# The last normalisation of a decoder layer, divided differently between ScalarE, VectorE and GpSimd

**Profile.** The page is one execution under the profiler, slowest core; times in us unless marked ns, Lnnn a source line. Parts: engine busy times, 40 slices in busy tenths (PEclk is TensorE's granted clock), DMA queues, the critical chain, the costliest instruction groups (busy, mean ns, idle before and its releaser), DMA issues.

```text
span 1030.9 us, 17052 instructions
## 1 busy us (share of the span) xinstructions
PE 990.6 (96%) x4850; PEld 789.3 (77%) x4850; DVE 635.0 (62%) x2155; ACT 485.3 (47%) x1531; POOL 349.0 (34%) x324
## 2 busy tenths in 40 slices
PE   7999999999799999999999999999988999999996
PEld 5776666666478888888888888888866788888884
DVE  4666767767635455554645555464588776777645
ACT  4447767776734454544545454454554222222313
POOL 1034455554504333242433324243155220222002
PEclk9999999999999999999999999999999999999998
DMA  6840000001214232332423233242132332223002
GB/s 222 254 137 19 21 23 22 21 12 33 71 37 128 72 119 82 89 114 72 127 71 117 81 96 109 70 128 61 40 131 77 123 122 81 81 81 122 0 0 82
DMA packets 78962, 86.29 MB, mean 84 GB/s; under 512 B 4800, under 2 KB 56128, under 8 KB 78912
## 3 DMA queue, kind: packets, MB, share of 16 engines
q1 hardware_dynamic: 78912, 85.70, 26.5%
HBM read 79.39 MB, written 6.29 MB: 83 GB/s over the span
## 4 chain that ended last, share of the span: by engine, by line
PE 83%; DVE 5%; issue 5%; ACT 2%; POOL 2%; DMA 2%; SPq 0%; POOLq 0%; ACTq 0%; DVEq 0%
PE bank L395 22%; PE bank L397 22%; PE bank L396 22%; PE bank L642 5%; PE bank L533 3%; PE bank L652 2%; PE bank L541 2%; POOL prob L1034 2%; PE bank L569 1%; PE bank L567 1%; PE bank L554 1%; DVE prob L1271 1%; DMA wqkv_r<-wqkv_dram 1%; DMA wv_r<-wv_dram 1%; DVE stats L1570 1%
## 5 line engine op out<-in xcount | busy, mean ns | idle before, releaser
L1034 POOL TENSOR_TENSOR prob<-prob,rinv 128x512 f32<-128x512 f32 x128 | 134.1, 1048 | 246.8 <-DVE rinv L1279 246.8
L855 ACT ACTIVATE prob<-prob,nmax 128x128 f32<-128x128 f32 x512 | 198.8, 396 | 1.7 <-DVE nmax L1271 1.7
L1271 DVE CUSTOM_DVE_ANT_0 prob<-bank,consts 128x128 f32<-128x128 f32 x512 | 117.6, 285 | 36.2 <-issue 36.2
L832 ACT ACTIVATE qc<-bank 128x512 f32<-128x512 f32 x64 | 38.3, 599 | 167.1 <-PE bank L397 167.1
L1400 DVE TENSOR_TENSOR pT_l<-bank,pT_h 128x512 fp32r<-128x512 f32 x64 | 44.1, 690 | 116.5 <-ACT pT_h L932 116.5
L395 PE MATMUL bank<-xnT_h,wq_h 128*128 128x512 f32 x256 | 105.8, 413 | 2.1 <-ACT xnT_h L817 1.5
L395 PE MATMUL bank<-wd_h,aT_h 128*128 128x512 f32 x256 | 106.1, 414 | 1.0 <-DVE aT_l L1405 0.5
L397 PE MATMUL bank<-xnT_h,wq_l 128*128 128x512 f32 x256 | 100.5, 393 | 0.0
L397 PE MATMUL bank<-wd_h,aT_l 128*128 128x512 f32 x256 | 100.5, 393 | 0.0
L396 PE MATMUL bank<-xnT_l,wq_h 128*128 128x512 f32 x256 | 100.5, 393 | 0.0
L396 PE MATMUL bank<-wd_l,aT_h 128*128 128x512 f32 x256 | 100.1, 391 | 0.0
(11 more groups left out here) (139 smaller groups left out, 2273.0 us busy)
## 6 DMA issues: line engine op xcount, KB each, us to landing
cw<-fw_dram SPq DMA_DIRECT2D x56, 192.0 KB, 2.7
cm<-fm_dram SPq DMA_DIRECT2D x56, 192.0 KB, 2.7
fw<-fw_dram SPq DMA_DIRECT2D x21, 512.0 KB, 3.5
fm<-fm_dram SPq DMA_DIRECT2D x21, 512.0 KB, 4.3
wq_r<-wq_dram SPq DMA_DIRECT2D x32, 256.0 KB, 2.9
wd_r<-wd_dram SPq DMA_DIRECT2D x32, 256.0 KB, 3.3
v_scratch<-v_st SPq DMA_DIRECT2D x16, 256.0 KB, 3.4
v_r<-v_scratch SPq DMA_DIRECT2D x16, 256.0 KB, 2.8
```

The lines of the kernel that those rows point to most:

```text
L832: act.activation(qc[:, e, bass.ts(h, 512)], bank[i][:, :], ACT.Copy).then_inc(q_copied, 1)
L855: a = act.activation(prob[:, i, e, :], prob[:, i, e, :], ACT.Exp, bias=nmax[:, i, e:e + 1], scale=-1.0, accum_out=rsum[:, i, e:e + 1])
L1034: pool.tensor_tensor(prob[:, i], prob[:, i], bcast(rinv[:, i, :], P, True), ALU.mult)\
L1271: m = dve.tensor_tensor_reduce(prob[:, i, e, :], score_bank[:, bass.ts(e, P)], cmask, -scale, 3.4e38, ALU.add, ALU.min, nmax[:, i, e:e + 1])
```

**Timings so far.**

| what | us |
|---|---|
| median time | 1033.02 |
| the profiled execution's own time | 1032.74 |
| its span | 1030.9 |
| TensorE busy | 990.6 (96%) |
| VectorE busy | 635.0 (62%) |
| ScalarE busy | 485.3 (47%) |
| GpSimd busy | 349.0 (34%) |
| last addition of a product begins | 1024.62 |
| last scaling on ScalarE begins | 1027.71 |

**Task.**

```python
def _layernorm(x, axis=-1, eps=1e-05):
    m = jnp.mean(x, axis=axis, keepdims=True)
    v = jnp.var(x, axis=axis, keepdims=True)
    return (x - m) / jnp.sqrt(v + eps)

x = _layernorm(x + _L0_attn_ref(x, L0_attn_w_qkv, L0_attn_w_o), axis=-1)
x = _layernorm(x + _L0_xattn_ref(x, ctx_4096, ctx_4096, ...), axis=-1)
x = _layernorm(x + _L0_ffn_ref(x, w1, mean_w1, w2, mean_w2, w3, mean_w3), axis=-1)
return x
```

**Patch.** ScalarE takes the statistics of blocks 0, 1 and 2: one pass with a running sum (`Identity`, `accum_out`) for the total, one (`Square` with minus the mean as bias) for the sum of squares; GpSimd turns the total into minus the mean and the squares into `varep`. VectorE keeps the statistics of blocks 3 to 7, and its additions of blocks 0 to 3 now stand directly ahead of block 3's statistics. GpSimd handles each block by itself. ScalarE scales blocks 0 to 5, VectorE blocks 6 and 7. The stores of blocks 6 and 7 are cut into two halves of 64 rows, one on SyncE's queue and one on ScalarE's.

```diff
-            for b in range(NB):
-                sp.wait_ge(ln_done, LN0 + 2 * NB + b + 1)
+            for b in range(6):
+                sp.wait_ge(act_ln, b + 1)
                 sp.dma_start(out_d[b], xs[:, b, :]).then_inc(out_done, 16)
-            sp.wait_ge(out_done, 16 * NB)
+            for b in (6, 7):
+                sp.wait_ge(dve_ln, b - 5)
+                sp.dma_start(out_d[b][0:64, :], xs[0:64, b, :]).then_inc(out_done, 16)
+            sp.wait_ge(out_done, 16 * 10)
...
-            for b in range(NB):
-                act.wait_ge(shift_ready, 2 if b < 4 else 2 * (b - 2))
+            def row_total(b):
+                act.wait_ge(ffn_added, 8 * NP - 8 + b + 1)
+                if b == 0:
+                    act.wait_ge(hf_done, 4 * NP)
+                act.activation(wf[:, b, 0:DM], xs[:, b, :], ACT.Identity, accum_out=total[:, b:b + 1])\
+                   .then_inc(total_ready, 1)
+
+            def row_squares(b):
+                act.wait_ge(mean_ready, b + 1)
+                act.activation(wf[:, b, DM:2 * DM], xs[:, b, :], ACT.Square, bias=total[:, b:b + 1],
+                               accum_out=squares[:, b:b + 1]).then_inc(squares_ready, 1)
+
+            def row_scaled(b):
+                act.wait_ge(last_shift_ready, b + 1)
                 act.activation(xs[:, b, :], xs[:, b, :], ACT.Identity, bias=shift[:, b:b + 1],
-                               scale=rstd[:, b:b + 1]).then_inc(ln_done, 1)
+                               scale=rstd[:, b:b + 1]).then_inc(act_ln, 1)
+
+            row_total(0)
+            row_total(1)
+            row_squares(0)
+            row_total(2)
+            row_squares(1)
+            row_squares(2)
+            for b in range(6):
+                row_scaled(b)
+            for b in (6, 7):
+                act.wait_ge(dve_ln, b - 5)
+                act.dma_start(out_d[b][64:128, :], xs[64:128, b, :]).then_inc(out_done, 16)
...
-            def last_shift(n, b, count):
...
-            deviation(2 * NB, 0, 4)
-            last_shift(0, 0, 4)
-            for t in range(4):
-                deviation(2 * NB + 1 + t, 4 + t)
-                last_shift(1 + t, 4 + t, 1)
+            def row_mean(b):
+                pool.wait_ge(total_ready, b + 1)
+                pool.tensor_scalar(total[:, b:b + 1], total[:, b:b + 1], -1.0 / DM, None, ALU.mult)\
+                    .then_inc(mean_ready, 1)
+
+            def row_deviation(b):
+
+                if b < 3:
+                    pool.wait_ge(squares_ready, b + 1)
+                    pool.tensor_scalar(varep[:, b:b + 1], squares[:, b:b + 1], 1.0 / DM, EPS, ALU.mult, ALU.add)\
+                        .then_inc(last_varep, 1)
+                    pool.wait_ge(last_varep, b + 1)
+                else:
+                    pool.wait_ge(varep_done, 2 * NB + b - 2)
+                pool.tensor_tensor(rstd[:, b:b + 1], varep[:, b:b + 1], cpow, ALU.pow).then_inc(last_rstd, 1)
+
+            def row_shift(b):
+
+                pool.wait_ge(last_rstd, b + 1)
+                if b >= 3:
+                    pool.tensor_scalar(total[:, b:b + 1], moments[:, b, 0:1], -1.0, None, ALU.mult)\
+                        .then_inc(mean_ready, 1)
+                pool.wait_ge(mean_ready, b + 1)
+                pool.tensor_tensor(shift[:, b:b + 1], total[:, b:b + 1], rstd[:, b:b + 1], ALU.mult)\
+                    .then_inc(last_shift_ready, 1)
+
+            row_mean(0)
+            row_mean(1)
+            row_mean(2)
+            for b in range(6):
+                row_deviation(b)
+                row_shift(b)
+            row_deviation(6)
+            row_deviation(7)
...
-                for t in range(4):
-                    ffn_add(p, 0, t)
+                if not last:
+                    for t in range(4):
+                        ffn_add(p, 0, t)
...
-            for b in range(4):
-                last_stats(b, 2 * NB + b)
-            dve.wait_ge(moments_done, 2 * NB + 4)
-            dve.tensor_scalar(varep[:, 0:4], moments[:, 0:4, 1], EPS, None, ALU.add).then_inc(varep_done, 1)
+            def last_varep_of(b, n):
+                last_stats(b, n)
+                dve.wait_ge(moments_done, n + 1)
+                dve.tensor_scalar(varep[:, b:b + 1], moments[:, b, 1:2], EPS, None, ALU.add).then_inc(varep_done, 1)
+
+            def row_scaled(b):
+                dve.wait_ge(last_rstd, b + 1)
+                dve.tensor_scalar(xs[:, b, :], xs[:, b, :], moments[:, b, 0:1], rstd[:, b:b + 1], ALU.subtract,
+                                  ALU.mult).then_inc(dve_ln, 1)
+
             for t in range(4):
-                b = 4 + t
+                ffn_add(NP - 1, 0, t)
+            last_varep_of(3, 2 * NB)
+            for t in range(4):
                 ffn_add(NP - 1, 1, t)
-                last_stats(b, 2 * NB + b)
-                dve.wait_ge(moments_done, 2 * NB + b + 1)
-                dve.tensor_scalar(varep[:, b:b + 1], moments[:, b, 1:2], EPS, None, ALU.add).then_inc(varep_done, 1)
+                last_varep_of(4 + t, 2 * NB + 1 + t)
+            row_scaled(6)
+            row_scaled(7)
```

More of the change, by code:

```diff
@@ L93, in decoder_layer @@
         shift = sb("shift", [P, NB])
+        total = sb("total", [P, NB])
+        squares = sb("squares", [P, NB])
         nmax = sb("nmax", [P, 4, NE])
@@ L222, in decoder_layer @@
         shift_ready = sem("shift_ready")
+        total_ready, mean_ready, squares_ready = sem("total_ready"), sem("mean_ready"), sem("squares_ready")
+        last_varep, last_rstd, last_shift_ready = sem("last_varep"), sem("last_rstd"), sem("last_shift_ready")
+        act_ln, dve_ln = sem("act_ln"), sem("dve_ln")
         xnT_turned, xnT_h_ready, xnT_l_ready = sem("xnT_turned"), sem("xnT_h_ready"), sem("xnT_l_ready")
```

**Effect.** The kernel needs nearly the same time, 0.23% less.

The changed kernel took 1030.7 us (median of 20 runs, 1028.67 to 1032.47) against 1032.73 us of the kernel before (median of 20, 1031.25 to 1035.25). The medians differ by 2.0 us. The ratio is 0.9977, 95% interval 0.9968 to 0.9985: faster by 0.23%. Ratios here are taken from the means of the executions, so they differ a little from the quotient of two medians. One of the 17 executions of the kernel before that stand against the experiments was slow (1674.33 us, granted clock 0.558) and is in no ratio. The span of the profiled execution fell from 1030.9 to 1028.9 us.

What follows compares the result with a forecast made beforehand. TensorE bounds up to its last product, then GpSimd the tail: last scaling near 1027.0, store near 1029.3, 1.6 us less than 1030.9 or a little more, so about 1031.3 us, range 1029.9 to 1032.9; within 0.3%: 0.85.

Steps and rivals of the forecast that it cites:

- the additions of blocks 4 to 7 start some 2.3 us earlier: VectorE in the tail: three of four leading statistics go, about 0.8 us each, so these additions start near 1017.1.
- GpSimd would bind: Tail: GpSimd starts at 1017.3, six chains end near 1025.0, two powers near 1026.4, block 7's scaling near 1027.0.
- The prediction's other branch: Tail, if VectorE's list set the end: last epsilon near 1024.1, two 0.54 us scalings, 2.4 us store, end near 1027.6.
- The term that was mis-sized: the store: Behind the last scaling: 2.4 us of store to the end of the span, as in the kernel before.
- The strongest way to the slower side: Blocks 6 and 7: scalings moved to VectorE take 2.6 us instead of 0.54, 4.1 us more, giving 1035.4 us.

**Why the prediction was right or wrong.**

The predicted 1031.3 us and the measured 1030.7 lie close, and both say a little faster. But two terms of the sum were mis-sized in opposite directions, and the step that named the bottleneck failed. Block 7's last scaling came 1.6 us earlier than forecast, and the stores behind it took 1.1 us more than forecast; that the total came within 0.6 us is in good part luck.

**Main cause, and it was forecast.** The time fell by 2.0 us (ratio 0.9977, 0.9968 to 0.9985) because three of the four statistics that stood in front of block 4's addition on VectorE went to ScalarE, which was idle there. The forecast that the additions of blocks 4 to 7 start some 2.3 us earlier measured 2.25 us (from block 3's addition to block 7's, 9.25 us became 7.00). With VectorE scaling blocks 6 and 7 and their stores cut, as in the change, but all statistics left on VectorE, that stretch was 9.26 us and the kernel took 1033.85 us against 1033.09, ratio 1.0001 (0.9989 to 1.0014): the gain goes with the statistics.

**The step that failed: GpSimd would bind.** The prediction let six chains of 1.29 us on GpSimd start after four ScalarE passes of 1.0 us and end the last power near 1026.4. It ended at 1024.81, and GpSimd had stood idle for 0.67 us ahead of it, waiting for VectorE. Three sizes were off. The pass does not take 0.81 plus 0.19 us: a sum pass takes 0.62 and a square pass 0.71 us from start to start. Both are shorter than the 0.81 us scaling that stood for them, and the read of the accumulator (0.19 us) runs beside the end of its pass and the start of the next one; four passes took 2.66 us, not 4.0. Then the chains began at 1016.06, not 1017.3. And the six of them took 6.78 us (1016.06 to 1022.84), 1.13 us each, not 1.29. In a kernel where ScalarE scales every block and GpSimd makes eight full chains, the last scaling ended only 0.63 us later. Block 7's power there still began 0.08 us after its epsilon was added, as in the changed kernel, so GpSimd was not the limit there either.

**VectorE set the end.** The prediction's other branch, in which VectorE's list ends last, was the true one. It put the last epsilon near 1024.1 (it was added by 1023.95) and the end of the last scaling near 1025.2 (measured 1025.40). The second agreement is partly luck: that branch counted two scalings of 0.54 us one behind the other and left out block 7's power. In the trace block 6's scaling runs beside that power, and what follows the epsilon is the power (0.78 us) and one scaling (0.55 us).

**The term that was mis-sized: the store.** The prediction let the span end 2.4 us behind the last scaling, as before, and did not price the cut into halves of 64 rows. It was 3.50 us. With whole stores put back in the changed kernel, the tail was 2.39 us and the kernel took 1029.46 us against 1033.09 (ratio 0.9956, 0.9938 to 0.9973). Over all traces the tail is 2.38 to 2.42 us in three kernels with whole stores from SyncE and 3.50 to 3.76 us in three with halves of 64 rows. The reason is the shape. Halves of 64 rows from one queue alone took 0.56 to 0.60 us to issue (a whole block 0.33) and moved at about 200 GB/s, with the DMA engines about as busy as at the whole store's 340 on average. Halves by columns, over the same two queues at the same moment, were issued in 0.33 and 0.37 us and left a tail of 2.56 us. A whole block from ScalarE's queue left 2.51 us. The Trainium skill, "SBUF — State Buffer", section "Door 1: The DMA port swizzle", states that partitions 0 to 63 reach 8 of the 16 ports that DMA uses and 64 to 127 the other 8; the lower rate agrees with that. The same page, in "Can I just issue two DMAs to hit both halves?", says that two such transfers at once serialize. That agrees roughly: with both queues at work the halves of the changed kernel moved at some 220 GB/s on average, against 200 from one queue, and landed up to 3.1 us after their issue where a whole block took 2.0.

**The strongest way to the slower side did not come.** The prediction feared that VectorE's two scalings would take 2.6 us each; they took 0.54 and 0.55 us. Moving them there is worth 0.63 us together: GpSimd's shift and its waits fall away and a pass of 0.81 us becomes one of 0.55, while block 7's power takes 0.21 us more beside block 6's scaling.

So the late bottleneck that was forecast was absent (the predicted last scaling near 1027.0, measured 1025.40) and the store that was not forecast took 1.1 us back. The 2.0 us gained are 2.25 from the statistics and 0.63 from the scaling, less 1.12 for the cut stores, plus 0.24 us ahead of the tail, which is within the scatter of the executions.

**What to carry to other kernels.**

In a tail with little work left, follow one engine's list in order: work that stands on the busy engine ahead of a step whose input is ready sooner, and that can go to an idle engine, was worth nearly its full duration, here three statistics of about 0.8 us for 2.25 us. VectorE's list still ends late: block 7's addition begins at 1022.13, about 1.6 us after TensorE's last product is done (an estimate from the start of its last matmul at 1020.14 and its 0.39 us). Before naming another engine the new limit, count its steps by start to start and not by adding durations. Don't cut a final store by partitions: a DMA over 64 partitions was slower to issue and moved at some 200 GB/s instead of 340 or more, and even halves of 128 partitions over two queues gained nothing over one whole store.

**What the runs showed of the hardware that was not expected.**

- A DMA of 64 rows of 2 KB takes longer to issue (0.49 to 0.60 us) than one of 128 rows of 2 KB (0.33 us). The runs don't show why; it went together with the halved rate of the transfer.
- A power on 128x1 takes 0.55 to 0.58 us on GpSimd, but 0.78 us in each trace where VectorE's 128x512 scaling had begun 0.16 to 0.17 us before it, and 0.57 us again where ScalarE scaled in its place. Beside VectorE's statistics and its additions it did not grow. The Trainium skill, "SBUF — State Buffer", section "Who interferes with whom", says that VectorE's tensor_scalar can enter a mode that takes the port pair it shares with GpSimd. That the power grows only beside that instruction fits; no run here shows the port itself, and why it grows by 0.21 us, when the scaling runs on for 0.38 us, stays open. In the changed kernel the 0.21 us lie on the path of block 7.
- ScalarE's read of its accumulator (0.19 us by the rows) costs nothing between passes: the next pass starts 0.63 us after the start of a pass of 0.63.
- On ScalarE a 128x512 pass without per-row inputs (the sum pass) takes 0.62 us, with a per-row bias (the square pass) 0.71 us, with a per-row bias and scale (the scaling) 0.81 us.
